# A graph network layer on one core: edge features kept in memory instead of computed twice

**Trace summary.** One profiled execution on the slowest core, in us unless ns is written; L12 is line 12 of the kernel. 1 busy time (PEld: TensorE's weight loads), 2 busy tenths in 40 slices (PEclk: granted clock), 3 DMA queues, 4 the chain that ended last, 5 costly groups with the idle time before them and its releaser, 6 DMA issues. The chain is left out here.

```text
span 3423.0 us, 38159 instructions
## 1 busy us (share of the span) xinstructions
PE 1690.7 (49%) x8808; PEld 1469.6 (43%) x8808; DVE 1049.7 (31%) x3138; ACT 592.3 (17%) x1185; POOL 2425.8 (71%) x2548
## 2 busy tenths in 40 slices
PE   5555899999999642222222222234222222222224
PEld 4411789998889532222222222224222222222223
DVE  6666444444545441111111111112111111111113
ACT  3266334444535321000000000001000000000000
POOL 5777776666777447777777777755777777777773
PEclk9855555555656655555555555555555555555555
DMA  5443433333434221111111111112111111111112
GB/s 138 119 116 114 124 89 97 90 100 92 120 94 112 56 49 39 39 39 39 39 39 39 39 39 39 39 33 55 40 39 39 39 39 39 39 39 39 39 39 49
DMA packets 165467, 214.27 MB, mean 63 GB/s; under 512 B 103866, under 2 KB 110494, under 8 KB 165230
## 3 DMA queue, kind: packets, MB, share of 16 engines
q0 software_dynamic: 81744, 133.07, 18.0%
q1 hardware_dynamic: 83502, 79.93, 7.9%
q10 hardware_dynamic: 112, 0.22, 0.0%
HBM read 186.81 MB, written 26.22 MB: 62 GB/s over the span
## 5 line engine op out<-in xcount | busy, mean ns | idle before, releaser
L758 POOL DMA_INDIRECT gathered<-gather_tab,src_stage x2496 | 2388.8, 957 | 913.4 <-issue 752.5
L1147 PE MATMUL bank<-work,gathered 128*96 128x42 f32 x3328 | 614.7, 365 | 1485.8 <-DMA gathered<-gather_tab,src_stage 1481.3
L1147 PEld LDWEIGHTS bank<-work,gathered 128*96 128x96 f32 x3328 | 562.2, 274 | 1538.6 <-issue 1538.6
L1175 DVE TENSOR_TENSOR aggT<-aggT,bank 96x42 f32 x416 | 81.1, 195 | 1685.6 <-PE bank L1147 1685.6
L923 PE MATMUL bank<-w3e,work 128*128 128x96 f32 x1664 | 465.7, 424 | 0.0
L923 PEld LDWEIGHTS bank<-w3e,work 128*128 128x128 f32 x1664 | 415.4, 306 | 51.2 <-issue 45.4
L832 ACT COPY src_stage<-src_cols 128x16 int32 (+1 forms) x143 | 28.7, 201 | 2087.9 <-DMA gathered<-gather_tab,src_stage 2087.9
L933 PE MATMUL bank<-work 128*98 128x42 f32 x1664 | 275.4, 337 | 14.4 <-ACT work L978 14.3
L933 PEld LDWEIGHTS bank<-work 128*98 128x98 f32 x1664 | 274.0, 265 | 15.3 <-ACT work L978 15.3
L922 PE MATMUL bank<-work 127*128 127x96 bf16 x832 | 225.6, 271 | 6.2 <-DMA work<-p_tab 4.2
L978 ACT ACTIVATE work<-work 128x384 f32<-128x384 f32 x208 | 109.1, 524 | 389.6 <-DVE work L1037 389.0
(11 more groups left out here) (153 smaller groups left out, 1012.3 us busy)
## 6 DMA issues: line engine op xcount, KB each, us to landing
gathered<-gather_tab,src_stage POOLq DMA_INDIRECT x2496, 2.5
work<-rel_tab SPq DMA_DIRECT2D x52, 512.0 KB
work<-edge_tab SPq DMA_DIRECT2D x104, 144.0 KB
stash_tab<-gathered POOLq DMA_DIRECT2D x13, 768.0 KB, 4.3
gathered<-stash_tab SPq DMA_DIRECT2D x13, 768.0 KB
gather_tab<-rows SPq DMA_DIRECT2D x36, 192.0 KB
work<-p_tab SPq DMA_DIRECT2D x208, 23.6 KB
p_tab<-p_piece SPq DMA_DIRECT2D x12, 288.0 KB, 3.5
```

The lines of the kernel that those rows point to most:

```text
L758: pool.indirect_dma_start(k.gathered[:, t, :], None, k.gather_tab, bass.IndirectOffsetOnAxis(ap=k.src_stage[:, t:t + 1], axis=0)).then_inc ...
L1147: ins = pe.matmul(k.bank[q % 2][0:D, 0:W], k.gathered[:, q * TQ + j, :], k.onehot[:, q % 2, j, :], start=(j == 0), stop=(j == TQ - 1))
```

**Starting point.**

| | before |
|---|---|
| median of 3 runs | 3409.07 us (3392.4 to 3424.61) |
| profiled execution, its own time | 3424.65 us |
| its span | 3423.0 us |
| TensorE matmul busy | 1690.7 us (49%) |
| TensorE weight load busy | 1469.6 us (43%) |
| VectorE busy | 1049.7 us (31%) |
| ScalarE busy | 592.3 us (17%) |
| GpSimd busy | 2425.8 us (71%) |
| TensorE granted clock, mean | 0.541 of full speed |
| DMA bytes | 214.27 MB, mean 63 GB/s |

**Computes.**

```
def _mlp(h, W, b, gamma, beta):
    h = jax.nn.relu(h @ W + b)
    mu, var = mean over rows, variance over rows
    return gamma * (h - mu) * rsqrt(var + EPS) + beta
...
edge_feat = _mlp(edge_attr, W_edge, b_edge, g_edge, beta_edge)        # (E, 4) @ (4, 96)
message = concatenate([x[row], x[col], edge_feat], axis=1)
message = _mlp(message, W_msg, b_msg, g_msg, beta_msg)                # (E, 288) @ (288, 96)
agg = segment_sum(message, col, num_segments=6250)
return agg + node_feat
...
# then twice: h = relu(gcn_conv(h, row, col, edge_weight, W, b)), with a gather of h[row] and a segment sum
```

**Modification.** The statistics stage writes each quad's relu output (96 by 512 fp32, 197 KB) to a new table in device memory, and the message pass loads it from there; its own product, its relu and its loads of the edge attributes go away. One buffer with four slots serves both stages. In the statistics stage the relu waits until the store of the quad four before has landed, and the next load of attributes is issued behind the stores of the chunk whose room it takes. In the message pass SyncE loads the features of quad q+4 once quad q's products are done; the loads of target indices and target rows, and of stashed rows, are issued from the same sequence. The core of the diff:

```diff
+    k.feature_tab = nc.dram_tensor("feature_tab", [NQ, D, QE], F32).ap()
...
+            def save_features(it, c):
+                for q in range(c * QC, (c + 1) * QC):
+                    n = it * QI + q
+                    sp.wait_ge(edge_act, nth(n))
+                    sp.dma_start(k.feature_tab[ds(n, 1), :, :].rearrange("a d e -> d (a e)"), edge_buffer(k, q))\
+                      .then_inc(features_saved[q % SB], 16)
+
+            for c in range(CI):
+                load_stack(sp, k, c, c).then_inc(landed[c], 16)
+            with sp.Fori(0, NI - 1) as it:
                 for c in range(CI):
-                    sp.wait_ge(edge_mm, nth(it * QI + (c - 2) * QC + QC - 1))
-                    load_stack(sp, k, c, it * CI + c).then_inc(landed[c], 16)
+                    save_features(it, c)
+                    sp.wait_ge(edge_mm, nth(it * QI + c * QC + QC - 1))
+                    load_stack(sp, k, c, it * CI + CI + c).then_inc(landed[c], 16)
+            for c in range(CI):
+                save_features(NI - 1, c)
+            for i in range(SB):
+                sp.wait_ge(features_saved[i], 16 + 16 * NQ // SB)
+            sp.wait_ge(buffers_ready, 1)
...
                     act.wait_ge(edge_stat, nth(n - SB))
+                    act.wait_ge(features_saved[q % SB], (it * (QI // SB) + q // SB) * 16 + 16)
                     act.activation(edge_buffer(k, q), k.bank[q % SB][0:D, :], ACT.Relu,
                                    bias=col(k, "L0_gnn_b_edge")).then_inc(edge_act, 1)
...
 def edge_buffer(k, q):
-    return (k.edgeT if q % SB < 2 else k.edgeT_more)[0:D, q % 2, :]
+    return k.edgeT[0:D, q % SB, :]
...
+        def features(it, q):
+            it, q = it + q // QR, q % QR
+            sp.dma_start(edge_buffer(k, q), k.feature_tab[ds(it * QR + q, 1), :, :].rearrange("a d e -> d (a e)"))\
+              .then_inc(self.features_landed[q % SB], 16)
...
+        def turn(it, last):
+            for q in range(QR):
+                n = it * QR + q
+                sp.wait_ge(self.pre_done, nth(n))
+                if not last or q + SB < QR:
+                    features(it, q + SB)
+                if q % QC == QC - 1 and (not last or q // QC + 2 < RC):
+                    sp.wait_ge(self.onehotT_done, nth(n))
+                    targets(it, q // QC + 2)
+                if q == 2 * QC - 1 and not last:
...
+                    sp.wait_ge(self.add_done, nth(it * QR + QC - 1))
+                    rows_back(it + 1)
...
-            pe.matmul(k.bank[q % 2][0:D, :], k.w_edge_stack[:, :],
-                      k.estack[:, q // QC % 2, (q % QC) * QE:(q % QC + 1) * QE], start=True, stop=True)\
-              .then_inc(self.edge_product, 1)
...
-            pe.wait_ge(self.edge_relu, nth(n))
+            pe.wait_ge(self.features_landed[q % SB], it * (16 * QR // SB) + 16 * (q // SB + 1))
...
-                ins = pe.matmul(out, k.edgeT[:, q % 2, e], k.w3e[:, :], start=False, stop=True)
+                ins = pe.matmul(out, k.edgeT[:, q % SB, e], k.w3e[:, :], start=False, stop=True)
...
-            act.activation(k.edgeT[0:D, q % 2, :], k.bank[q % 2][0:D, :], ACT.Relu,
-                           bias=col(k, "L0_gnn_b_edge")).then_inc(self.edge_relu, 1)
```

More of the change, by code:

```diff
@@ L145, in allocate @@
     FW = DE * EP // P
-    work = sb("work", [P, 9232])
+    work = sb("work", [P, 10256])
     k.edge_raw = work[:, 0:FW]
@@ L159, in allocate @@
     k.estack = view([2, QC * QE], BF16, KE)
-    k.edgeT = view([2, QE])
+    k.edgeT = view([SB, QE])
     k.drow = view([2, QC * QE], BF16)
@@ L167, in allocate @@
     k.msg_sq = view([2, TQ, D])
-    k.edgeT_more = work[:, at[0] - 2 * QE:at[0]].rearrange("p (a e) -> p a e", a=2)
     at[0] = 0
@@ L177, in allocate @@
     k.edge_tab = nc.dram_tensor("edge_tab", [NS * DE, EP], BF16).ap()
+    k.feature_tab = nc.dram_tensor("feature_tab", [NQ, D, QE], F32).ap()
     k.rel_tab = nc.dram_tensor("rel_tab", [NQ, QE], BF16).ap()
     k.base_tab = nc.dram_tensor("base_tab", [2, QB], F32).ap()
-PHASE_SEMS = 94
+PHASE_SEMS = 98
 def named(nc, k, *names):
@@ L324, in first_phase @@
     stash_saved = dict(zip(range(1, RC), named(nc, k, *[f"stash_saved{c}" for c in range(1, RC)])))
+    features_saved = named(nc, k, *[f"features_saved{i}" for i in range(SB)])
     message = MessagePass(nc, k, ring, stash_saved)
@@ L388, in _ @@
             sp.wait_ge(stack_clear, 1)
-            with sp.Fori(0, NI) as it:
-                for c in range(CI):
-                    sp.wait_ge(edge_mm, nth(it * QI + (c - 2) * QC + QC - 1))
-                    load_stack(sp, k, c, it * CI + c).then_inc(landed[c], 16)
+            def save_features(it, c):
[7 more added lines that the diff above has]
+            with sp.Fori(0, NI - 1) as it:
+                for c in range(CI):
+                    save_features(it, c)
[6 more added lines that the diff above has]
+            sp.wait_ge(buffers_ready, 1)
             for i in range(2):
@@ L573, in _ @@
             act.sem_inc(edge_act, CREDIT)
+            for i in range(SB):
+                act.sem_inc(features_saved[i], 16)
             with act.Fori(0, NI) as it:
@@ L582, in _ @@
             act.activation(k.aff[:, 2:3], k.aff[:, 1:2], ACT.Sqrt, bias=k.eps[0:D, :]).then_inc(edge_root, 1)
-            act.wait_ge(buffers_ready, 1)
             message.scalar(act)
@@ L852, in __init__ @@
         self.k, self.ring, self.saved = k, ring, saved
-        self.sems = named(nc, k, "staged", "turns", "add_done", "edge_product", "edge_relu",
+        self.sems = named(nc, k, "staged", "turns", "add_done",
                           "onehotT_done", "onehot_done", "pre_done", "relu_done", "square_done", "seg_done", "sum_done",
[L855 to L860, removed]
+                          "rows_landed0", "rows_landed1", "p2_landed0", "p2_landed1", "reloaded", "square_added")
+        (self.staged, self.turns, self.add_done, self.onehotT_done,
+         self.onehot_done, self.pre_done, self.relu_done, self.square_done, self.seg_done, self.sum_done) = self.sems[0:10]
+        self.rows_landed, self.p2_landed = self.sems[10:12], self.sems[12:14]
+        self.reloaded, self.square_added = self.sems[14:16]
+        self.features_landed = named(nc, k, *[f"features_landed{i}" for i in range(SB)])
     def gpsimd(self, pool):
@@ L866, in sync @@
         k = self.k
[L867 to L876, removed]
-                    if self.saved:
[L879 to L891, removed]
@@ new lines, in targets @@
+        def targets(it, c):
+            it, c = it + c // RC, c % RC
+            i = it * RC + c
+            sp.dma_start(k.drow[:, c % 2, :], k.rel_tab[ds(i * QC, QC), :].rearrange("q e -> (q e)")
+                         .unsqueeze(0).broadcast_to([P, QC * QE])).then_inc(self.rows_landed[c % 2], 16)
+            bases = [window_base(sp, k, it * QR + c * QC + q) for q in range(QC)]
+            for q in range(QC):
+                slot = (c % 2) * QC + q
+                sp.dma_start(k.p2w[0:NS * W, slot, :], k.p2_tab[ds(bases[q], W), :]
+                             .rearrange("w (s d) -> (w s) d", s=NS)).then_inc(self.p2_landed[c % 2], 16)
@@ new lines, in features, with rows_back @@
+        def features(it, q):
+            it, q = it + q // QR, q % QR
+            sp.dma_start(edge_buffer(k, q), k.feature_tab[ds(it * QR + q, 1), :, :].rearrange("a d e -> d (a e)"))\
+              .then_inc(self.features_landed[q % SB], 16)
+        def rows_back(it):
+            sp.dma_start(k.gathered[:, 0:CT, :].rearrange("p t d -> p (t d)"),
+                         k.stash_tab[:, ds(it, 1), :].rearrange("p a w -> p (a w)")).then_inc(self.reloaded, 16)
+        def turn(it, last):
[8 more added lines that the diff above has]
+                if q == 2 * QC - 1 and not last:
+                    if self.saved:
+                        for s in range(1, RC):
+                            sp.wait_ge(self.saved[s], stash_uses(s) * 16)
+                    sp.wait_ge(self.add_done, nth(it * QR + QC - 1))
+                    rows_back(it + 1)
@@ L893, in tensor @@
+        features(0, 0)
+        features(0, 1)
+        targets(0, 0)
+        if self.saved:
+            sp.wait_ge(self.saved[stash_place(0)], 16)
+        rows_back(0)
+        features(0, 2)
+        features(0, 3)
+        targets(0, 1)
+        turns_of_quads(sp, turn)
     def tensor(self, pe):
         k = self.k
-        for s in (self.edge_product, self.pre_done, self.seg_done):
+        for s in (self.pre_done, self.seg_done):
             pe.sem_inc(s, CREDIT)
[L898 to L903, removed]
-            pe.matmul(k.bank[q % 2][0:D, :], k.w_edge_stack[:, :],
-                      k.estack[:, q // QC % 2, (q % QC) * QE:(q % QC + 1) * QE], start=True, stop=True)\
-              .then_inc(self.edge_product, 1)
@@ L940, in turn @@
             for q in range(1, QR if last else QR + 1):
-                if not last or q + 1 < QR:
-                    edge(it, q + 1)
                 message(it, q)
```

(6 more changed lines are left out.)

**Effect.** Run time went up by 1.6%.

The kernel became slower: 3472.94 us against 3415.11 us (medians of ten runs each), a ratio of 1.0158, 95% interval 1.0123 to 1.0193. The profiled execution took 3464.97 us, its span is 3463.3 us, against 3424.65 and 3423.0 us before.

What follows compares the result with a forecast made beforehand. The prediction took the gathers to bound the message pass and stores with four recycled buffers to lengthen the statistics stage: +68 - 42 = +26 us, so 3437 us, range 3390 to 3530.

Steps and rivals of the forecast that it cites:

- the gathers would then bind: Message pass: TensorE falls to about 3.65 us a quad, so GpSimd's three gathers a quad, 3.75 us, set the pace.
- The 42 us: Message pass: forecast shortening at gather pace, to about 775 us instead of 817.
- 36 us of waiting: Message pass: gathers wait only 36.3 us for freed rows between 395 and 1135 us; only that comes back before they bind.
- 1.25 us a quad: Statistics stage: estimated pace with stores and four buffers to recycle, 260 us in all, 68 more.
- The gathers' lead: Start of the message pass: the lead of 48 tiles, already as far as the ring allows, hides little of the longer stage.
- The sum: Whole kernel: +68 us in the statistics stage and -42 us in the message pass give +26 us, so 3437 us.
- the range: Whole kernel: forecast time between 3390 and 3530 us, the wide side being a store that costs 1.6 us a quad.
- The way to the other side: Statistics stage: stores hide behind relu and statistics, growth is 20 us or less, time about 3380 us; no separate chance.

**Why the prediction was right, and where it was off.**

**The main cause.** The change is slower because the statistics stage takes 288.1 us instead of 191.6, and the message pass gives back only about 54 of those 96 us. The stage is long because two new round trips through the DMA queue come up once for every four quads: each relu waits until the store of the quad four before it has landed, and each load of attributes is issued behind four stores. In the change itself the second is the one that shows, as the product waits 190.4 us for attribute loads and the relu 20.9 us for stores. Lifting one of them left the stage at 285.6 us (load ahead of the stores) or 278.6 us (eight feature slots instead of four). Lifting both brought it to 245.6 us and the whole kernel from 1.0158 (1.0123 to 1.0193) of the time before to 1.0041 (1.0000 to 1.0082), with all 41 MB still stored and loaded. That is 42.5 of the 96.5 us. The bytes have a part too: with both waits in place, but one row of 96 stored, the stage took 237.7 us, 50.4 less than in the change.

**The pass: right in size, not in what limits it.** The prediction said that TensorE and the gathers were almost level in the message pass (4.2 and 3.75 us a quad), that TensorE would come down to 3.65 us, and that the gathers would then bind, so that removing 122 us of products would shorten the pass by only 42 us. It shortened by 54 us in the traces, from 817 to 763. Two steps were off. At the clock of 0.50 TensorE did 537 to 548 matmuls in 100 us, 3.74 to 3.82 us a quad, some 0.45 us less than before (504 to 514, 4.18 to 4.27) and not the whole 0.59 us that the product had been busy. And the gathers did not bind: TensorE was busy 753.5 of the 763.4 us of the pass, and the adds of the gathered rows waited 50.6 us for it and at most 0.3 us for a gather. The gathers were close: from 476.5 to 1197.5 us GpSimd issued them one behind the other, 1.25 us apart, 3.75 us a quad, where the whole pass, at times with a higher clock, went at 3.67 us a quad (763.2 over 208); the 48 tiles that lay ready at its start covered the difference. The 42 us also do not follow from the prediction's own figures: 36 us of waiting, or 208 quads at 3.75 us (780), give 36 or 37.

The pass was 756 to 776 us long in all six kernels that load the features, whether it started at 402 or at 458 us, so that an earlier start went straight into the end. With one row of 96 stored the pass started 55 us earlier than in the change and the kernel took 1.0008 (0.9982 to 1.0034) of the time before, not 1.0158.

**The statistics stage: right kind, wrong size.** The prediction reckoned 1.25 us a quad, 260 us, 68 more than before; it was 1.385 us, 288.1, 96.5 more. It worked from what the DMA engines could move (1.12 us a quad at best) and added a little for the four buffers. But in the change the engines were busy 0.77 of the time at 241 GB/s (200 to 320 us), and with eight slots and the earlier load they moved 271. Much of the time went to waiting for a trip to end: with one row of 2 KB stored and the load ahead of the stores, the relus still waited 103.6 us for their slots. The Trainium skill, "SBUF — State Buffer", section "The DMA setup-cost knee", says that every DMA pays a roughly fixed 2 us that doesn't shrink with its bytes, mostly until the landing is confirmed. The traces agree in kind and show more: in the change the stores of 197 KB landed 2.2 to 7.0 us after their issue, 3.8 at the median (160 to 340 us), and in single turns with the load ahead it was 3.1 us from the issue of a store of 2 KB to the free slot and 4.75 us for one of 197 KB, in a queue shared with other transfers.

**The load behind the stores: not seen.** The prediction had no term for it. In the change the load of a room was issued only after the chunk's relus and stores, and in the turn read from the trace its data were used 7.2 us later; over the stage the product waited 190.4 us for such loads in place of 90.6.

**The gathers' lead: right.** The prediction said that 48 tiles of lead hide little of a later start. GpSimd issued the last gather that its ring could take at 415.6 us and stood until the pass freed rows at 476.5 us; it waited 61.7 us for rows, against 36.3 before.

**The sum.** +26 us was forecast, as +68 - 42; the traces show +93 - 54 + 1 = +40, and the medians +58. (From 3409 us +26 gives 3435, not the 3437 written.) The direction was right, and of the chances, slower by over 1% had the most, 0.47. That the range held the time owes something to luck: the start of the pass was missed by 25 us one way and its length by 12 the other, and the range was 140 us wide. The way to the other side, stores that hide behind relu and statistics so that the stage grows by 20 us or less, didn't come about: even with eight slots and the load ahead the stage grew by 54 us, and the kernel took 1.0041 of the time before.

**What stays open.** With both waits lifted the stage is still 54 us longer than before, the product waits 148.0 us for attribute loads, and the DMA share is 0.83. Whether that is the bytes alone was not separated: one stored row with eight slots was not tried. Nor is it shown how much of the time the shorter pass gives back in a typical execution. With the stores alone, and the features computed twice, the kernel took 1.0274 (1.0199 to 1.0350) of the time before, but its four executions ran from 3477.65 to 3540.48 us, and the clock over the pass differed between the traced executions (0.62 in that kernel, 0.56 before, 0.54 in the change). At the clock of 0.50 a quad cost it 4.2 us, as before the change, though its pass started nearly as late as in the change (452.3 and 457.5 us).

**What to carry to other kernels.**

A store that lets a buffer go free is a round trip, and it is paid once per turn of the buffers; here even 2 KB kept a slot for 3.1 us. Divide that trip, read from the trace, by the number of buffers and compare it with the time of one step before trusting a bandwidth sum: 4.75 us over four slots are 1.19 us, and a quad took 0.92 us before. When a stage has two such loops, lifting one may show little, as here (285.6 and 278.6 us of 288.1); the trace of that run names the other, and the two must be tried together. And what work taken off an engine is worth is read per step at the clock it runs at: here some 0.45 us a quad, not the 0.59 us that the instruction was busy.

**What the runs showed of the hardware.**

With the load ahead of the stores and four slots, a store of 2 KB kept its slot for 3.1 us from its issue in the turn read from the trace, one of 197 KB for 4.75 us: 96 times the bytes for half as much time again. Over the whole stage these two kernels took 1.15 and 1.37 us a quad.

The granted clock of TensorE rose and fell again as the message pass of the change began, as these stretches show (us, busy us by engine, clock, DMA).

```profile
420.00:440.00 20.00, 7.75 (x16) 2.74 (x16) 10.84 (x19) 10.60 (x18) 0.00 (x0) 0.50 0.62 197
440.00:460.00 20.00, 11.14 (x45) 6.57 (x46) 10.94 (x21) 0.78 (x3) 0.00 (x0) 0.62 0.57 170
460.00:480.00 20.00, 18.51 (x185) 17.73 (x184) 14.27 (x50) 9.26 (x20) 2.83 (x3) 1.00 0.48 143
480.00:500.00 20.00, 16.40 (x110) 16.07 (x110) 10.24 (x35) 6.39 (x13) 15.23 (x16) 0.65 0.69 186
500.00:520.00 20.00, 20.00 (x103) 18.05 (x102) 8.84 (x28) 4.97 (x10) 15.13 (x17) 0.50 0.43 112
```

In the statistics stage, up to 440 us, TensorE was busy 5.8 to 7.8 of every 20 us at 0.50 (1.2 GHz), and from 440 to 445 us it did nothing. From 449.4 us it ran 24 products one behind the other; the clock was still 0.50 from 450 to 455 us and 0.98 from 455 to 460. From 460 to 480 us it stood at 1.00 (2.4 GHz), with 18.51 of 20 us busy and 185 matmuls. From 500 us on it was 0.50 again, with TensorE busy all the time and 103 matmuls in 20 us.
